# Two coefficients per token spread over the channels by DMA instead of by TensorE, with reordered lists

**Profiler page.** One profiled execution on the slowest core, in us unless ns is written; L12 is line 12 of the kernel. 1 busy time (PEld: TensorE's weight loads), 2 busy tenths in 40 slices (PEclk: granted clock), 3 DMA queues, 4 the chain that ended last, 5 costly groups with the idle time before them and its releaser, 6 DMA issues. The chain is left out here.

```text
span 1987.3 us, 99671 instructions; the slowest of 8 cores (1957.4 to 1987.3 us)
## 1 busy us (share of the span) xinstructions
PE 1893.9 (95%) x40520; PEld 1315.8 (66%) x40520; DVE 1580.8 (80%) x4919; ACT 1513.5 (76%) x4874; POOL 592.7 (30%) x1177
## 2 busy tenths in 40 slices
PE   6978999999999999999999999999999999999997
PEld 3445776777776766767776767677676767676653
DVE  7837888789887979888897979887888889796523
ACT  3357888888878878888888888888888888787312
POOL 4203322333232333233332323332223333233201
PEclk9978999999989999999999999989999999998799
DMA  5000000000000000000000000000000000002001
GB/s 163 1 16 19 4 21 3 3 21 4 21 3 20 3 21 4 21 4 4 21 4 20 4 21 3 21 3 21 3 21 4 4 22 4 3 4 89 4 2 48
DMA packets 15981, 33.86 MB, mean 17 GB/s; under 512 B 2716, under 2 KB 5544, under 8 KB 15144
## 3 DMA queue, kind: packets, MB, share of 16 engines
q1 hardware_dynamic: 15240, 26.17, 4.1%
q10 hardware_dynamic: 288, 1.31, 0.2%
HBM read 25.11 MB, written 2.36 MB: 14 GB/s over the span
## 5 line engine op out<-in xcount | busy, mean ns | idle before, releaser
L833 PE MATMUL h_ps_wide<-yT,wqkv 128*128 128x512 f32 x1152 | 623.9, 640 | 4.5 <-ACT h_v L1226 2.3
L725 POOL COPY full<-h_N 32x128 f32<-32x128 f32 x256 | 104.3, 407 | 705.5 <-DVE h_N L1738 696.8
L1721 DVE TENSOR_TENSOR h_keys<-h_keys,h_decay_up 128x512 f32<-128x512 f32 x384 | 266.0, 693 | 13.1 <-PE h_ps_high L958 6.0
L1199 ACT ACT_TABLE_LOAD x195 | 250.2, 1283 | 3.4
L833 PEld LDWEIGHTS h_ps_wide<-yT,wqkv 128*128 128x128 f32 x1152 | 186.8, 194 | 74.5 <-issue 59.1
L1254 ACT ACTIVATE h_unread<-h_sq_e 128x128 f32<-128x128 f32 x512 | 152.0, 301 | 1.9
L1430 ACT COPY h_w<-h_ps_chain 128x128 f32<-128x128 f32 x256 | 67.1, 262 | 112.9 <-PE h_ps_chain L1071 110.5
L1760 DVE SCALAR_TENSOR_TENSOR h_rhs<-h_vT,h_beta,h_ps_chain 128x128 f32<-128x128 f32 x240 | 82.4, 343 | 87.2 <-PE h_ps_o L1061 55.4
L1547 DVE SCALAR_TENSOR_TENSOR h_v<-raw,conv_tab,h_v 128x512 f32<-128x512 f32 x192 | 141.9, 739 | 9.7 <-ACT h_v L1226 9.5
L1547 DVE SCALAR_TENSOR_TENSOR h_keys<-raw,conv_tab,h_keys 128x512 f32<-128x512 f32 x192 | 143.2, 746 | 5.9 <-ACT h_keys L1226 3.5
L958 PE MATMUL h_ps_low<-h_keys 128*32 128x16 f32 (+1 forms) x6656 | 141.6, 195 | 4.4 <-issue 3.1
(11 more groups left out here) (234 smaller groups left out, 4742.3 us busy)
## 6 DMA issues: line engine op xcount, KB each, us to landing
wqkv<-in_wq SPq DMA_DIRECT2D x16, 256.0 KB, 2.6
wqkv<-in_wk SPq DMA_DIRECT2D x16, 256.0 KB, 3.1
wqkv<-in_wv SPq DMA_DIRECT2D x16, 256.0 KB, 3.9
yT<-in_wo SPq DMA_DIRECT2D x1, 4096.0 KB, 13.5
f_x<-in_x SPq DMA_DIRECT2D x2, 1024.0 KB, 11.0
f_w<-in_ffn_w SPq DMA_DIRECT2D x4, 256.0 KB, 4.4
f_x<-in_x SPq DMA_DIRECT2D x4, 256.0 KB, 7.2
x<-in_x SPq DMA_DIRECT2D x1, 1024.0 KB, 14.5
```

The costliest lines, as they stand in the source:

```text
L725: a = pool.tensor_copy(full("inverse", j)[strip, :, strip], by_chunk(block_inverse(j), 32)[strip, :, :])
L833: mm = pe.matmul(out[:, :], M["wqkv"][:, n % 2, x, t * P:(t + 1) * P], M["yT"][:, t, i * TT:(i + 1) * TT], start=(t == 0), stop=(t == sh.k ...
L1199: nc.scalar.preload_act_table_set(name)
L1721: dve.tensor_tensor(both, both, by, ALU.mult).then_inc(Sm["scaled"], 1)
```

**Timings so far.**

- time, median of 3: 1983.98 us (1981.7 to 1986.51)
- profiled execution: 1989.02 us, span of its slowest core 1987.3 us, the others 1957.4 to 1972.3 us
- TensorE busy (PE): 1893.9 us, 95% of the span
- TensorE weight loads (PEld): 1315.8 us, 66%
- VectorE (DVE): 1580.8 us, 80%
- ScalarE (ACT): 1513.5 us, 76%
- GpSimd (POOL): 592.7 us, 30%
- granted TensorE clock: 0.961 on the slowest core, 0.972 to 0.977 on the others
- DMA: 33.86 MB, 17 GB/s over the span

**Reference program.**

```python
x = x + 0.5 * ffn(layernorm(x))
q, k, v = (short_conv(y @ W.T) for W in (Wq, Wk, Wv))      # y = layernorm(x); 4 taps, then silu
v_hat = k @ Wsv.T;  e = v_hat - v
s = [l2(e), l1(e), 1 - cos(v_hat, v)]                      # three features per token and head
beta = sigmoid(mlp_b(s));  amp = mlp_a(s)                  # two numbers per token and head
r = k / norm(k)
g = -exp(A_log) * softplus(r * amp[..., None] + dt_bias)   # a decay per token and channel
def step(S, (q_t, k_t, v_t, g_t, b_t)):
    S = S * exp(g_t)[..., None]
    delta = (v_t - k_t @ S) * b_t
    S = S + outer(k_t, delta)
    return S, (q_t * scale) @ S
o = rmsnorm(o) * norm_w * sigmoid(gate);  x = x + o @ Wo.T
x = x + 0.5 * ffn(layernorm(x))
```

**Change tried.** Each coefficient (`col` 1 is `amp`, `col` 0 the key's coefficient) is written by SyncE's queue from SBUF to a small DRAM buffer as 128 rows of 4 numbers, and read back as one row of 512 onto all 128 partitions, into an SBUF buffer with two places for each coefficient. There the token number runs as (row, chunk), so the two multiplies read it with a stride of 4 elements. The transposes leave TensorE's list, and the two coefficients leave the rotation of the PSUM banks, whose order of use changes. The lists of TensorE, VectorE, ScalarE and GpSimd are put in another order, in which each pass of the loop also begins at another function of the item; `decay_logits`, the softplus, `token_sums` and the last levels of the scores now stand in the pass after. Weight loads are issued at other places of SyncE's list. A GpSimd DMA scratch is set to 8192 bytes.

```diff
@@ the order in which the two PSUM banks are used @@
-WIDE = (("bc_c", "mix", 3), ("k", "project", 2), ("qc", "project", 1), ("gate", "finish", 2), ("q", "project", 2),
-        ("kT", "inverse", 2), ("vT", "project", 2), ("oT", "finish", 5), ("bc_a", "mix", 2), ("vhat", "project", 2),
-        ("v", "project", 1))
+WIDE = (("q", "project", 2), ("gate", "finish", 2), ("k", "project", 2), ("qc", "project", 1), ("oT", "finish", 5),
+        ("vT", "project", 2), ("kT", "inverse", 2), ("v", "project", 1), ("vhat", "project", 2))
...
+    def in_chunks(ap):
+        return ap.rearrange("p (u n) -> p u n", u=NU)
+
+    def spread(j, col):
+
+        return M["bc"][:, col, j % 2, :].rearrange("p (n u) -> p u n", u=NU)
@@ SyncE @@
+            def broadcast(j, col, made, kept, landed, read):
+
+                if not runs("mix", j):
+                    return
+                need(sp, made, made.at(j, 1))
+                need(sp, landed, landed.upto(j - 2))
+                sp.dma_start(d["cols"][col, j % 2, :, :], M["coef"][:, col, :]).then_inc(kept.sem, 16)
+                need(sp, kept, kept.at(j, 16))
+                need(sp, read, read.upto(j - 2))
+                sp.dma_start(M["bc"][:, col, j % 2, :], d["cols"][col, j % 2, :, :].rearrange("p n -> (p n)").unsqueeze(0).to_broadcast([P, TT]))\
+                  .then_inc(landed.sem, 16)
+
             for j in range(slots):
-                if j % NT == 0:
-                    load_weights(j // NT + 1)
+                load_gate_weights(j + 3)
                 load_out_weights(j)
-                load_gate_weights(j)
+                broadcast(j, 1, amp, col_a, bc_a, xraw)
+                broadcast(j, 0, coef, col_c, bc_c, kc)
+                if j == 0:
+                    load_weights(1)
+                elif j % NT == NT - 1:
+                    load_weights((j + 1) // NT + 1)
@@ TensorE @@
-            def spread(j, name, col, made, signal):
-
-                if not runs("mix", j):
-                    return
-                need(pe, made, made.at(j, 1))
-                out = claim(j, name)
-                for u in range(NU):
-                    mm = pe.transpose(out[:, u * P:(u + 1) * P], M["coef"][:, col, u:u + 1].to_broadcast([P, P]),
-                                      M["ident"][:, :])
-                mm.then_inc(signal.sem, 1)
...
-                spread(j - 3, "bc_c", 0, coef, bc_c)
...
-                spread(j - 2, "bc_a", 1, amp, bc_a)
@@ VectorE @@
-                need(dve, bc_a, bc_a.at(j, 1))
+                need(dve, bc_a, bc_a.at(j, 16))
                 need(dve, decay, decay.upto(j - 1))
-                dve.tensor_tensor(M["x"][:, :], plain(i), wide(j, "bc_a")[:, :], ALU.mult).then_inc(Sm["xraw"], 1)
+                dve.tensor_tensor(in_chunks(M["x"][:, :]), in_chunks(plain(i)), spread(j, 1), ALU.mult).then_inc(Sm["xraw"], 1)
...
-                need(dve, bc_c, bc_c.at(j, 1))
+                need(dve, bc_c, bc_c.at(j, 16))
                 need(dve, from_s, from_s.upto(j - 1))
-                dve.tensor_tensor(decayed("mix", j), plain(i), wide(j, "bc_c")[:, :], ALU.mult).then_inc(Sm["kc"], 1)
+                dve.tensor_tensor(in_chunks(decayed("mix", j)), in_chunks(plain(i)), spread(j, 0), ALU.mult).then_inc(Sm["kc"], 1)
@@ the new VectorE list, from its first line to the second multiply, and its end @@
             for j in range(slots + 5):
+                right_side(j - 3, 1)
+                conv_tap(j - 3, XK, 0)
+                invert(j - 3, 3)
+                turn_inverse(j - 3, 3)
+                conv_tap(j - 3, XK, 1)
+                pick(j - 3, 0)
+                scale_up(j - 3, 1)
+                pick(j - 3, 1)
+                conv_tap(j - 3, XK, 2)
+                new_state(j - 3, 1)
+                invert(j - 3, 4)
+                scale_up(j - 3, 2)
+                turn_inverse(j - 3, 4)
+                finish_scale(j - 3)
+                right_side(j - 3, 2)
+                decay_logits(j - 3)
+                pick(j - 3, 2)
+                coefficients(j - 3)
+                scale_up(j - 3, 3)
+                soft_delta(j - 3)
+                errors(j - 3)
+                agreements(j - 3)
+                pick(j - 3, 3)
+                new_state(j - 3, 2)
+                scale_up(j - 3, 4)
+                right_side(j - 3, 3)
                 pick(j - 3, 4)
...
+                scale_up(j - 3, 5)
+                take_sums(j - 3)
+                right_side(j - 2, 0)
+                scaled_keys(j - 3)
...
+                scale_up(j - 2, 0)
                 logits(j - 2)
...
+        M["bc"] = sb("bc", [P, 2, 2, TT])
...
-    nc = bacc.Bacc("TRN2", target_bir_lowering=False, num_devices=cores)
+    nc = bacc.Bacc("TRN2", target_bir_lowering=False, num_devices=cores, dynamic_dma_scratch_size=8192)
...
+    d["cols"] = nc.dram_tensor("cols", (2, 2, P, NU), F32, kind="Internal").ap()
```

More of the change, by code:

```diff
@@ L469, in heads_program @@
     coef = sig("coef", "mix", 1)
-    bc_c = sig("bc_c", "mix", 1)
-    bc_a = sig("bc_a", "mix", 1)
+    col_c = sig("col_c", "mix", 16)
+    col_a = sig("col_a", "mix", 16)
+    bc_c = sig("bc_c", "mix", 16)
+    bc_a = sig("bc_a", "mix", 16)
     kc = sig("kc", "mix", 1)
@@ L545, in reader @@
             return raw[NAMES.index(name)], 1
-        return {"qc": (q_carried, 1), "bc_a": (xraw, 1), "gate": (gtanh, 1), "bc_c": (kc, 1), "vhat": (sq_hh, 1),
+        return {"qc": (q_carried, 1), "gate": (gtanh, 1), "vhat": (sq_hh, 1),
                 "vT": (v_out, 1), "kT": (k_out, 1), "oT": (o_gated, 1)}[name]
@@ L797, in _ @@
             for j in range(slots + 5):
-                longer_decays(j - 2, 1)
[L799 to L806, removed]
-                start_inverse(j)
[L808 to L812, removed]
+                longer_decays(j - 3, 2)
+                query_key(j - 2)
+                longer_decays(j - 3, 3)
+                decayed_q(j - 3)
+                place_turned(j - 2)
+                place_inverse(j - 2)
+                soft_rest(j - 2)
+                longer_decays(j - 3, 4)
+                soft_add(j - 2)
+                longer_decays(j - 3, 5)
+                place_query_scores(j - 2)
+                longer_decays(j - 3, 6)
+                longer_decays(j - 2, 0)
+                longer_decays(j - 2, 1)
+                start_inverse(j)
         @block.tensor
@@ L1128, in _ @@
             for j in range(slots + 5):
+                write_state(j - 3, 2)
+                project(j - 2, XV, (2,))
                 project(j - 2, XV, (3,))
-                spread(j - 3, "bc_c", 0, coef, bc_c)
+                out_products(j - 3, 4)
+                read_state(j - 3, 3)
+                level_x6(j - 3)
+                solve(j - 3, 3)
+                token_sums(j - 3)
+                products(j - 3, 5)
+                out_products(j - 3, 5)
                 write_state(j - 3, 3)
+                project(j - 2, XQ, (0,))
@@ L1132, in _ @@
                 correct6(j - 3)
-                out_products(j - 3, 4)
-                products(j - 3, 6)
-                level_x(j - 2, 1)
+                project(j - 2, XQ, (1,))
+                project(j - 2, XQ, (2,))
+                out_products(j - 3, 6)
+                gate_rows(j - 2)
                 project(j - 2, XK, (0,))
                 project_q_carry(j - 1)
-                gate_rows(j - 2)
-                out_products(j - 3, 5)
+                project(j - 2, XQ, (3,))
@@ L1140, in _ @@
                 read_state(j - 2, 0)
+                project(j - 2, XK, (1,))
+                project(j - 2, XK, (2,))
+                level_x(j - 2, 1)
+                products(j - 3, 6)
                 correct(j - 2, 1)
-                project(j - 2, XK, (1,))
-                project(j - 2, XQ, (0,))
+                turn_o(j - 5)
+                project(j - 2, XK, (3,))
+                turn_features(j - 2)
                 solve(j - 2, 0)
-                out_products(j - 3, 6)
-                products(j - 2, 0)
@@ L1147, in _ @@
                 level_x(j - 2, 2)
-                project(j - 2, XK, (2,))
-                project(j - 2, XK, (3,))
+                hidden(j - 2)
                 write_state(j - 2, 0)
                 correct(j - 2, 2)
-                products(j - 2, 1)
-                project(j - 2, XQ, (1,))
-                turn_features(j - 2)
+                products(j - 2, 0)
+                second_layer(j - 2)
                 read_state(j - 2, 1)
                 level_x(j - 2, 3)
-                project(j - 2, XQ, (2,))
@@ L1158, in _ @@
-                project(j - 2, XQ, (3,))
+                turn_v(j - 2)
+                out_products(j - 2, 0)
+                correct(j - 2, 3)
                 turn_k(j - 2)
                 solve(j - 2, 1)
-                correct(j - 2, 3)
-                hidden(j - 2)
-                products(j - 2, 2)
[L1164 to L1168, removed]
-                products(j - 2, 3)
@@ L1170, in _ @@
```

(129 more changed lines are left out.)

**Estimate beforehand.** TensorE was taken to bound the kernel: 59 us of transposes off its path (about 61 us at mean clock 0.96), less 13 us of waits, left a gain near 48 us, so 1936 us, range 1914 to 1965.

**After the run.** The edit cost 10.5% of the run time.

The changed kernel takes 2198.0 us, median of four runs (2177.5 to 2214.35), where the kernel before took 1982.97 us beside it (1981.7 to 1986.51). The ratio is 1.1047, 95% interval 1.097 to 1.1123: some 215 us slower, where 1936 us was forecast. The profiled execution is the longest of the four, 2214.35 us. Some executions of a kernel run in a slower state than the others, this one among them, so every ratio here compares fast executions alone; the three others, 2177.5 to 2198.22 us, were granted 0.862 to 0.899 of full clock by core.

A forecast was written before the change was run, and what follows sets the result against it.

The forecast's parts named there:

- Eight transposes less are 59 us off the path.: TensorE's stream: two sets of four transposes, 0.49 and 0.43 us, leave each tile; 64 x 0.92 = 59 us gained.
- What is added lies on SyncE and the DMA queues: Two transfers in a row per coefficient, 5 to 7 us from coefficient to multiply, mostly covered by over ten VectorE instructions.
- VectorE keeps its two multiplies.: VectorE's two multiplies stay; its 25.46 us of work in 28.00 leave little to spare once a tile is 0.9 us shorter.
- I allow 0.2 us a tile for waits.: Waits of VectorE's in-order list that reach TensorE: 0.2 us a tile, 13 us in all, taken off the gain.
- The way to the slower side: Coefficient, transfers, softplus, decay and scaled keys close too late; VectorE stands 1.2 us a tile: about 2002 us; slower 0.09.

**Why the prediction was wrong.**

**The main cause.** The DMA transfers that took the transposes' place, with the reading of what they bring, are the largest term of the loss. With all of them added to the kernel before, and nobody reading what they bring, it took 2086.5 us for 1981.3, 5.5% more. In the new lists they cost 58 us as mere traffic and 67 us by being read (about half of it waiting, half a strided read), 125 of some 217 us between 1981.3 and 2198.0. The second cause is the new order of the engines' lists, 81 us between two kernels with the same work for every engine (2072.3 and 1991.6 us). Traffic and waiting without the strided read come to 92 us, which the noise does not set apart from these 81. Removing the transposes, which was to bring 59 us, brought nothing: 10 us in the other direction.

**"Eight transposes less are 59 us off the path."** This step failed first. The stretch it was read from was at full clock with TensorE always busy, and the 0.92 us a tile was read rightly from there. But with the transposes left out and nothing in their place the kernel took 1991.6 us for 1981.3. The granted clock of its cores was 0.947 to 0.957 where the profile of the kernel before had 0.961 to 0.977, and TensorE's waits for others rose from 0.4 to 15.2 us in 1600. The transposes had been nearly free: eight such transposes more, put into the new lists, left the time at 1.044 of the kernel before (within 0.011) and raised the clock, from between 0.891 and 0.924 to between 0.926 and 0.944. The prediction took the clock as given, and the clock followed what the list held. By estimate the gain went into 18 us more of standing and some 30 us of slower work in the middle 1600; whether the thinner stream or the added waits lowered the clock there is not separated.

The Trainium skill, "TensorE: Matmul & The Clock Gate", section "Part 1: The HAM clock gate", says that the throttled state is the default and that TensorE's activity releases it, and names two states that one sees, 1.2 and 2.4 GHz. The traces agree on these two: 2 us windows of the new lists without transfers read 1.00 or 0.50, with values between only where it changes. (Two other runs show 0.81 as well, on the cores of one die, for 50 to 131 us of the middle 1600.) They also show the clock falling to 0.50, and staying there for 10 us, while TensorE's records fill all of the time, with matmuls of at most 128 columns ahead of the fall.

**"What is added lies on SyncE and the DMA queues", with only its latency to cover.** The latency was well estimated: 5 to 7 us from coefficient to multiply, and the trace has 2.5 us for the store and 4.3 us for the load. The missing term was the traffic. TensorE's standing with no releaser rose from 28.5 to 73.9 us in 1600 us once the transfers ran beside the kernel before, with gaps in the middle of rows of equal matmuls while the DMA engines were at 0.74. 37 of the 39 gaps of 0.5 us or more ended 1.1 to 1.6 us after a 16 KB packet of an instruction queue, on the same DMA engines, had ended: TensorE's instructions came late. With the lower clock, 0.94 for 0.98, that accounts for the loss in about equal parts. Stores of 2 KB in rows of 16 bytes cost 2.4%, loads of 256 KB cost 2.1%.

**"VectorE keeps its two multiplies."** It kept them at another price, 1111 and 1138 ns for 681 and 686, since the landed row is read with a stride of 4 elements. Read in order they took 732 and 755 ns and the kernel 2164.2 us for 2198.0. The diff showed the stride. The Trainium skill, "SBUF — State Buffer", section "Door 1: The DMA port swizzle", says that SBUF is read in lines of 16 bytes and that each access that crosses to a new line pays for it. Here every element lies in a line of its own, and the trace agrees that this costs, 1.08 us in the median against 0.69 us in order. The same passage counts a stride of 4 float32 as still free; the measurement says otherwise, and it decides.

**"I allow 0.2 us a tile for waits."** Waiting for the transfers was 29.5 us on VectorE in the changed kernel's slowest core, 0.5 us a tile. The new order of the lists was the larger miss: 1.3 us a tile with nothing transferred, and not by longer standing. TensorE stood for 48 us of the middle 1600 with the new lists and for 52 with the old ones. The loss lies in its busy time, where the clock was at half for 362 us on the slowest core against 126. By estimate, 236 us more at half speed lose up to 118 us of work, which is enough for all of the 81 us.

VectorE became slower too. The 384 scalings of the keys take 817 ns in the new lists for 679 in the old ones, the same instructions on the same operands (0.138 x 384 = 53 us of VectorE), without any transfer. The trace says which: the 109 scalings during which GpSimd runs a TENSOR_TENSOR take 1.15 us in the mean, the other 275 take 0.69. The Trainium skill, "SBUF — State Buffer", section "Who interferes with whom", says that a VectorE instruction with both inputs in SBUF contends with a GpSimd instruction that reads SBUF; the longer durations agree. In the old lists 40 scalings overlap one so and take 0.69 us all the same, and GpSimd's decay products together take no longer in the new lists (209 us for 212), so which of the two is held up seems to go with the order; that is argued. This reaches the time only through TensorE's waits for other engines, which rose from 15.2 to 30.2 us of 1600, while its standing with no releaser fell from 32 to 15. What each single move in the lists did stays open.

**The way to the slower side** that was named, a loop of coefficient, transfers and decay closing 1.2 us a tile too late, gave 2002 us. The direction came out, and the mechanism, waiting for the transfers, is one of the smaller terms, about 34 us of 217. The larger ones, the traffic and the new order by itself, are not in it.

**What to carry to other kernels.**

Before work is taken off a bound TensorE, ask whether it holds the clock up in a stretch of short matmuls: eight transposes more a tile cost nothing that could be measured in one arrangement here, and the removal of eight gained nothing in another. A transfer on an idle queue has a price even if nobody waits for it, here 105 us for 256 of them in 2 ms, and the stores of 2 KB in rows of 16 bytes cost as much as loads of 256 KB; measure it by adding the transfers to the old kernel unread. When a change also reorders the lists, run the new lists without it, for here they lost 81 us by themselves.

**What the runs showed that was not expected.**

- TensorE's clock was 0.50 for 10 us, from 1018 to 1028 us, with TensorE busy for all of it and for the 4 us ahead of it. Busy share and clock are separate readings.
- Stores of 2 KB, 128 of them in 2 ms, cost 2.4% (1.6 to 3.2%) of a kernel that waits for none of them except on SyncE, and ahead of the next writing of a tile of 8 numbers per partition.
- A VectorE multiply of 128x512 floats with one operand at a stride of 16 bytes took 1.08 us in the median, against 0.69 us in order.
- Eight added 128x128 transposes a tile, 512 in all, left the ratio to the kernel before at 1.044, within 0.011, and shortened the time at the half clock level.
- TensorE's standing with no releaser ends, in 37 of 39 gaps of 0.5 us or more, 1.1 to 1.6 us after a 16 KB packet of an instruction queue; unread transfers more than doubled it.
- A VectorE multiply of two SBUF operands took 0.69 us alone and 1.15 us in the mean when a GpSimd TENSOR_TENSOR ran beside it, in one order of the lists, and 0.69 us in both cases in another.
